# Out-degree count of a four-layer GNN kernel: one-hots stored in column pairs, with the operands of the counting matmuls exchanged

## The chip, the cores and the metric

The kernel runs on one NeuronCore of a Trainium2 chip. The metric is the device time of one execution in microseconds; the time of a version is the median of several executions.

## What is computed

Four graph layers run over 6250 nodes with 256 features and 100,000 edges (`src`, `dst`, with `dst` sorted). The change touches one input of the first layer, the number of edges that leave each node:

```python
ones = jnp.ones((src.shape[0],), feats.dtype)
deg_out = jnp.clip(jax.ops.segment_sum(ones, src, num_segments=n), 1.0)
deg_in = jnp.clip(jax.ops.segment_sum(ones, dst, num_segments=n), 1.0)
h = feats * jax.lax.rsqrt(deg_out)[:, None]
m = jax.ops.segment_sum(h[src], dst, num_segments=n) * jax.lax.rsqrt(deg_in)[:, None]
```

Everything else (the mixture of experts, the other three layers, the norms and the output) is the same in both versions.

## The kernel before

`prepare` is the first stage. Node n is stored as lane n mod 125 of tile n // 125, so 6250 nodes are T = 50 tiles of P = 125 lanes. The edge list lies as 125 partitions of EC = 800 columns. `prepare` loads the ids, counts how many destinations lie below each tile bound (VectorE and ScalarE share that), and builds tables of windows in a long chain of small steps between VectorE and TensorE. Last comes the count of outgoing edges.

For that count `split_node` turns the source ids into a tile and a lane number, and L501 and L502 cast both to bf16. Then a loop runs over 800 columns in groups of COLS = 8, with two buffers (k = 0, 1) for each kind of one-hot, so it has 50 turns of two groups. For each group VectorE waits until TensorE has finished with the buffer (`s_used`), compares 8 columns of lane numbers with 0 to 124 (L508: 8 x 125 = 1000 results a partition) and 8 columns of tile numbers with 0 to 49 (L510: 400 results). TensorE waits for both (`s_hot`) and issues 8 matmuls (L555), each over the 125 partitions of one column, with the lane one-hot as the stationary operand (125 columns) and the tile one-hot streamed through it (50 columns). All 800 add up in one PSUM bank, `hist`, as lanes by tiles, so that L513 can take the maximum with 1 straight from it. Two matmuls with zeros open and close the sum (L549, L558).

`bc` inserts a dimension and repeats the operand over it. In the comparisons before, the repeated dimension of the id operand is the innermost one. Nothing in VectorE's queue stands behind L513 but the barrier at the end of the block, which all five engines pass together; `group_edges` (skipped for sorted destinations) and `load_windows` come after it. The block's transfers (copies of edge arrays by ScalarE's queue, zeros for the experts' rows and the load of `x` by SyncE's) are issued ahead of the loop and waited for at the end of the block.

Other lines that the prediction speaks of: L413 casts the counting row 0 to 124 to bf16 before the ids are used; L540 and L541 are f32 matmuls shortly ahead of the loop; L928 and L935 are f32 matmuls of a later stage, L1756 a bf16 matmul of the experts; L2160 turns a 50 x 125 f32 tile in a later stage. An f32 matmul appears in the trace as two passes.

Of the kernel before, what the change touches and what calls it, by code (L numbers as in the profile page):

```python
# [28 lines left out]
BF16 = mybir.dt.bfloat16  # L29
ALU = mybir.AluOpType  # L30
# [7 lines left out]
P = 125  # L38
T = N // P
# [111 lines left out]
def bc(ap, axis, shape):  # L151
    return ap.unsqueeze(axis).broadcast_to(shape)
# [130 lines left out]
def prepare(net, outb):  # L283

    a = net.a
    COLS = 8
    with net.phase("prep") as ph:
# [11 lines left out]
        middles, signs, s_sign = ph.sb("middles", [P, T]), ph.sb("signs", [P, T]), ph.sem("sign")  # L299
        s_float = ph.sem("float")  # L300
        tiles_bf, lanes_bf = ph.sb("tiles_bf", [P, EC], BF16), ph.sb("lanes_bf", [P, EC], BF16)
        iota_bf = ph.sb("iota_bf", [P, P], BF16)
        lane_hot = [ph.sb(f"lane_hot{k}", [P, COLS, P], BF16) for k in (0, 1)]
        tile_hot = [ph.sb(f"tile_hot{k}", [P, COLS, T], BF16) for k in (0, 1)]
        zero_bf = ph.sb("zero_bf", [P, P], BF16)
        CLEAR = 20
        zero, s_clear = ph.sb("zero", [P, CLEAR * D]), ph.sem("clear")
        bounds = ph.sb("bounds", [P, T])
# [24 lines left out]
        s_step, s_hot, s_used, s_hist = ph.sem("step"), ph.sem("hot"), ph.sem("used"), ph.sem("hist")  # L333
# [3 lines left out]
        hist, tile_h, first_h = net.bank[0], net.bank[1:3], net.bank[3:5]  # L337
# [3 lines left out]
        with ph.block() as block:  # L341
# [23 lines left out]
            def _(sp):  # L365
# [14 lines left out]
                sp.wait_ge(s_zero, 2)  # L380
                for g in range(2 * T // CLEAR):
                    for of in SPREAD:
                        sp.dma_start(outb[CLEAR * P * g:CLEAR * P * (g + 1), :].rearrange("(p r) d -> p (r d)", p=P)[of, :],
                                     zero[of, :]).then_inc(s_clear, 16)
                sp.wait_ge(s_b2_split, 5)
                for k in range(3):
                    sp.dma_start(net.b2_parts[k], b2_parts[k][:, :]).then_inc(s_clear, 16)
                sp.wait_ge(s_clear, 32 * (2 * T // CLEAR) + 48)
                sp.wait_ge(s_x, 32)
# [19 lines left out]
            def _(dve):  # L409
                step = Chain(dve, s_step)  # L410
                dve.memset(zero_bf[:, :], 0.0).then_inc(s_zero, 1)
                dve.wait_ge(s_const, 9)
                dve.tensor_copy(iota_bf[:, :], net.iota_i[0:P, 0:P])  # L413
                dve.tensor_scalar(middles[:, :], net.iota_i[0:P, 0:T], float(P), float(P) - 0.5, ALU.mult,
                                  ALU.add).then_inc(s_float, 1)
                step(dve.tensor_scalar(bounds[:, :], net.iota_i[0:P, 0:T], float(P), float(P), ALU.mult, ALU.add))
# [29 lines left out]
                for k in (0, 1):  # L446
                    of = slice(k * HALF, (k + 1) * HALF)
# [33 lines left out]
                for k in (0, 1):  # L481
                    of = slice(k * HALF, (k + 1) * HALF)
# [17 lines left out]
                split_node(step, dve, ids[0], tiles, lanes, whole)  # L500
                dve.tensor_copy(tiles_bf[:, :], tiles)  # L501
                step(dve.tensor_copy(lanes_bf[:, :], lanes))  # L502
                with dve.Fori(0, EC // COLS // 2) as g:
                    for k in (0, 1):

                        dve.wait_ge(s_used, 2 * g + 1 + k)
                        cols = ds(COLS * (2 * g + k), COLS)
                        dve.tensor_tensor(lane_hot[k][:, :, :], bc(lanes_bf[:, cols], 2, [P, COLS, P]),  # L508
                                          bc(iota_bf[:, :], 1, [P, COLS, P]), ALU.is_equal).then_inc(s_hot, 1)
                        dve.tensor_tensor(tile_hot[k][:, :, :], bc(tiles_bf[:, cols], 2, [P, COLS, T]),  # L510
                                          bc(iota_bf[:, 0:T], 1, [P, COLS, T]), ALU.is_equal).then_inc(s_hot, 1)
                dve.wait_ge(s_hist, 1)
                dve.tensor_scalar(net.deg_out[:, :], hist[0:P, 0:T], 1.0, None, ALU.max)  # L513

            @block.tensor
            def _(pe):
                pe.wait_ge(s_const, 9)
                pe.wait_ge(s_below, BY_SIGN + 3)
                pe.matmul(small[0:T, 0:1], count[:, :], net.ones[0:P, 0:1], start=True, stop=True).then_inc(s_cnt, 1)
                pe.matmul(small[0:1, 2:3], bad[:, :], net.ones[0:P, 0:1], start=True, stop=True).then_inc(s_cnt, 1)  # L520
                pe.matmul(small[0:T, 3:4], below[:, :], net.ones[0:P, 0:1], start=True, stop=True).then_inc(s_cnt, 1)
                pe.wait_ge(s_pairs, 1)
                pe.matmul(small[0:T, 1:2], net.tri[0:T, 0:T], col[:, 1:2], start=True, stop=True).then_inc(s_end, 1)
                pe.wait_ge(s_past, 1)
                for k in (0, 1):
                    of = past[:, k * HALF:(k + 1) * HALF]
                    pe.matmul(tile_h[k][0:1, 0:HALF], net.ones[0:T, 0:1], of, start=True, stop=True).then_inc(s_sum, 1)
                    pe.matmul(first_h[k][0:1, 0:HALF], col[:, 3:4], of, start=True, stop=True).then_inc(s_sum, 1)
                for g in range(GROUPS_W):
                    of = past[:, WG * g:WG * (g + 1)]  # L530
                    pe.matmul(by_window[0:WG, g:g + 1], of, col[:, 3:4], start=True, stop=True).then_inc(s_sum, 1)
                    pe.matmul(by_window[0:WG, GROUPS_W + g:GROUPS_W + g + 1], of, net.ones[0:T, 0:1],
                              start=True, stop=True).then_inc(s_sum, 1)
                pe.wait_ge(s_pair, 4)
                pe.matmul(small[0:T, 4:5], net.tri[0:T, 0:T], pairs_of[:, :], start=True, stop=True).then_inc(s_pair_end, 1)
                pe.matmul(net.bank[7][:, 0:GATES], net.ones[0:T, 0:Q], gate_in[:, :], start=True, stop=True).then_inc(s_pair_sum, 1)
                pe.wait_ge(s_pair_past, 1)
                for k in (0, 1):
                    of = past[:, k * HALF:(k + 1) * HALF]
                    pe.matmul(tile_h[k][:, 0:HALF], net.ones[0:T, 0:Q], of, start=True, stop=True).then_inc(s_pair_sum, 1)  # L540
                    pe.matmul(first_h[k][:, 0:HALF], skips_bc[:, :], of, start=True, stop=True).then_inc(s_pair_sum, 1)  # L541
                for g in range(GROUPS_W):
                    of, at = past[:, WG * g:WG * (g + 1)], 2 * GROUPS_W + g
                    pe.matmul(by_window[0:WG, at:at + 1], of, skips[:, :], start=True, stop=True).then_inc(s_pair_sum, 1)
                    pe.matmul(by_window[0:WG, GROUPS_W + at:GROUPS_W + at + 1], of, net.ones[0:T, 0:1],
                              start=True, stop=True).then_inc(s_pair_sum, 1)
                pe.wait_ge(s_zero, 2)

                pe.matmul(hist[0:P, 0:T], zero_bf[:, :], zero_bf[:, 0:T], start=True, stop=False,  # L549
                          skip_group_check=True).then_inc(s_used, 2)  # L550
                with pe.Fori(0, EC // COLS // 2) as g:
                    for k in (0, 1):
                        pe.wait_ge(s_hot, 4 * g + 2 + 2 * k)
                        for j in range(COLS):
                            mm = pe.matmul(hist[0:P, 0:T], lane_hot[k][:, j, :], tile_hot[k][:, j, :],  # L555
                                           start=False, stop=False, skip_group_check=True)
                        mm.then_inc(s_used, 1)
                pe.matmul(hist[0:P, 0:T], zero_bf[:, :], zero_bf[:, 0:T], start=False, stop=True,  # L558
                          skip_group_check=True).then_inc(s_hist, 1)


def group_edges(net):
# [1439 lines left out]
def gnn_kernel(nc, a, out):  # L2002
    with ExitStack() as ctx:
# [3 lines left out]
        tokens, outb = dram(nc, "tokens", [N, D]), dram(nc, "expert_rows", [2 * N + TOK_ROWS, D])  # L2007
        kept_hots = dram(nc, "kept_hots", [WINDOWS // BLOCK, Q, BLOCK * HOT_W])
        prepare(net, outb)
        group_edges(net)  # L2010
        load_windows(net)
# [200 lines left out]
```

## Time and profile before

| | us |
|---|---|
| median of 3 runs | 5718.02 (5711.95 to 5721.78) |
| the profiled execution | 5698.77 |
| its span, first to last instruction | 5696.9 |
| loop that counts outgoing edges | 160.7 (89.5 to 250.2) |

| engine | busy us of the span |
|---|---|
| TensorE matmuls | 4532.4 (80%) |
| TensorE weight loads | 3568.8 (63%) |
| VectorE | 3783.9 (66%) |
| GpSimd | 3599.6 (63%) |
| ScalarE | 1946.3 (34%) |

The profile shows one execution. Its page cuts the span into 40 slices of 142 us; a digit is the busy share of an engine in tenths. Other views group instructions by line and shape, list who waited for whom, give the instructions in order of time, or sum up a chosen window. PE is TensorE's matmuls, PEld its loads of the stationary operand, DVE is VectorE, ACT ScalarE, POOL GpSimd, SP SyncE. The "granted clock" is the share of TensorE's full clock that was recorded for a stretch. In a row of the timeline the first number is the start and the second the length, both in us; a merged row covers several instructions, whose number stands at its end.

### The profile page before, as it was taken

Reading aid. Unit: us, or ns where it says so; the run is one execution under the profiler, and the core shown is the slowest. Engines: PE = TensorE matmul, PEld = TensorE weight load, DVE = VectorE, ACT = ScalarE, POOL = GpSimd, SP = SyncE. Lnnn points to the kernel's source line nnn. Section 1 sums busy time; section 2 is a strip of 40 time slices with the busy share of each in tenths; the row PEclk is TensorE's granted clock in tenths of the full one; section 3 lists DMA queues with packets and bytes.
Section 4 is the critical chain, followed back from the end, with each engine's and each line's share of the span. In section 5 each row is a group of like instructions: output and inputs, shape, how many; then the busy total and the mean of one; then the engine's idle time right before and its main releaser. Section 6 shows DMA issues by size and latency. Waiting matters only on the chain. (4 is left out here: it accounts for less than half of the span.)

```text
span 5696.9 us, 103950 instructions
## 1 busy us (share of the span) xinstructions
PE 4532.4 (80%) x22391; PEld 3568.8 (63%) x22391; DVE 3783.9 (66%) x11700; ACT 1946.3 (34%) x6091; POOL 3599.6 (63%) x3930
## 2 busy tenths in 40 slices
PE   4577877786599996777777776676666799999998
PEld 3455555565399995555555554454333688888887
DVE  7846666667712126655555556666776799999997
ACT  1052222222022222422222252221000777777774
POOL 0147777776166661477777747777776377777771
PEclk9998899988799998999889988888777899999998
DMA  6045555554299996455555536666554388888884
GB/s 184 24 114 147 149 150 150 150 153 114 70 341 340 337 337 165 117 147 150 150 152 151 153 109 197 202 201 195 161 161 153 110 260 259 259 260 260 259 259 99
DMA packets 688908, 1046.77 MB, mean 184 GB/s; under 512 B 210427, under 2 KB 532825, under 8 KB 687664
## 3 DMA queue, kind: packets, MB, share of 16 engines
q0 software_dynamic: 174048, 461.21, 29.6%
q1 hardware_dynamic: 270449, 411.16, 22.7%
q10 hardware_dynamic: 243904, 168.82, 9.6%
q8 instruction: 174, 2.85, 0.2%
q14 instruction: 333, 2.73, 0.2%
HBM read 809.10 MB, written 237.32 MB: 184 GB/s over the span
## 5 line engine op out<-in xcount | busy, mean ns | idle before, releaser
L847 POOL DMA_INDIRECT agg_msg<-table,src_c x2346 | 2224.7, 948 | 714.3 <-issue 692.7
L955 PE MATMUL bank<-agg_msg,agg_hot 128*125 x4992 | 1667.0, 447 | 728.6 <-SPq L1050 529.7
L955 PEld LDWEIGHTS bank<-agg_msg,agg_hot 128*125 128x125 f32 x4992 | 1003.4, 216 | 1296.3 <-issue 1138.2
L873 DVE TENSOR_TENSOR acc<-acc,bank 125x256 f32 x2496 | 1048.6, 420 | 738.6 <-PE bank L955 713.5
L1932 POOL DMA_INDIRECT tp_src<-table,tp_idx x832 | 805.9, 969 | 299.2 <-issue 250.3
L1946 ACT ACTIVATE tp_hots<-tp_hot,tp_weight 128x125 f32<-128x125 f32 x2496 | 813.8, 390 | 276.7 <-PE bank L1963 235.4
L855 DVE TENSOR_SCALAR agg_hot<-iota_i,dst_p 128x126 f32<-128x126 f32 x2496 | 775.3, 312 | 52.9 <-PEq L1110 29.2
L1963 PEld LDWEIGHTS bank<-tp_msg,tp_hots 128*125 128x125 f32 x4992 | 679.8, 189 | 47.6
L1963 PE MATMUL bank<-tp_msg,tp_hots 128*125 128x128 f32 x4992 | 684.6, 274 | 0.0
L1997 DVE TENSOR_TENSOR acc<-acc,bank 125x512 f32 x832 | 612.7, 736 | 2.6 <-issue 1.3
L983 ACT ACTIVATE agg_made<-bank,agg_made 128x128 f32<-128x128 f32 x786 | 289.0, 368 | 858.9 <-PE bank L935 812.8
L1959 PE MATMUL bank<-tp_msg,tp_hot 128*125 128x256 f32 x1664 | 558.6, 418 | 28.6 <-DVE tp_msg L1984 27.2
L1984 DVE TENSOR_TENSOR tp_msg<-tp_weight,tp_src 128x384 f32<-128x384 f32 x832 | 505.9, 608 | 0.0
L935 PE MATMUL bank<-agg_fc,agg_hid 128*128 128x256 f32 x1572 | 493.3, 397 | 8.2 <-ACT agg_made L984 8.2
L974 ACT ACTIVATE agg_hid<-bank 128x384 f32<-128x384 f32 x262 | 128.7, 491 | 958.5 <-PE bank L928 945.9
L1793 DVE COPY ffn_res<-bank 128x256 f32<-128x256 f32 x162 | 68.8, 425 | 501.9 <-DMA expert_rows<-ffn_res,moe_row_of_place 461.4
L935 PEld LDWEIGHTS bank<-agg_fc,agg_hid 128*128 128x128 f32 x1572 | 316.8, 202 | 64.2 <-issue 11.8
L872 DVE TENSOR_TENSOR deg_in<-deg_in,bank 125x1 f32 x832 | 130.2, 156 | 334.1 <-PE bank L955 313.0
L1706 POOL DMA_INDIRECT ffn_rows<-tokens,moe_token_of x162 | 157.8, 974 | 281.6 <-issue 149.0
L1769 ACT ACTIVATE ffn_hid<-bank,ffn_b 128x128 f32<-128x128 f32 x648 | 185.2, 368 | 437.9 <-PE bank L1745 433.8
L1745 PE MATMUL bank<-ffn_cols,acc 128*128 128x128 f32 x2592 | 318.9, 276 | 6.1 <-DVE ffn_cols L1786 3.2
L1959 PEld LDWEIGHTS bank<-tp_msg,tp_hot 128*125 128x125 f32 x1664 | 245.3, 186 | 121.4 <-issue 39.6
(365 smaller groups left out, 5624.2 us busy)
## 6 DMA issues: line engine op xcount, KB each, us to landing
tp_weight<-edge_rows SPq DMA_DIRECT2D x832, 130.0 KB
edge_rows<-agg_made ACTq DMA_DIRECT2D x262, 390.0 KB, 3.6
acc<-in_L_w_laid_dram SPq DMA_DIRECT2D x162, 512.0 KB
acc<-in_L_gnn_w_dram SPq DMA_DIRECT2D x162, 512.0 KB
kept_hots<-acc ACTq DMA_DIRECT2D x208, 252.0 KB, 2.8
tp_hot<-kept_hots SPq DMA_DIRECT2D x208, 252.0 KB
agg_msg<-table,src_c POOLq DMA_INDIRECT x2346, 3.0
table<-tab_out SPq DMA_DIRECT2D x40, 560.0 KB
```

The lines of the kernel that those rows point to most:

```text
L847: pool.indirect_dma_start(out=msg[:, c % RING_C, 0:D], out_offset=None, in_=table[:, :], in_offset=bass.IndirectOffsetOnAxis(ap=net.src_c[ ...
L855: dve.tensor_scalar(hot[p % HOTS][:, :], net.iota_i[:, 0:HOT_W], net.dst_p[:, p:p + 1], None, ALU.is_equal).then_inc(s_hot, 1)
L873: dve.tensor_tensor(row, row, bank[0:P, 0:D], ALU.add).then_inc(s_add, 1)
L935: pe.matmul(wb[n % 2][:, 0:4 * MUL], hid[j % 2][:, c * Q:(c + 1) * Q], fc2[:, :, :].rearrange("p b n -> p (b n)"), start=True, stop=True). ...
L955: pe.matmul(net.bank[w % BANKS][0:P, 0:sums], hot[w % HOTS][:, 0:P], node_row(msg, slots[w]), start=True, stop=True).then_inc(s_sum, 1)
L1745: mm = pe.matmul(hidden[b % 2][:, j * Q:(j + 1) * Q], w1[b % R][:, c, j * Q:(j + 1) * Q], cols[b % 2][:, c, :], start=(c == 0), stop=(c == ...
L1932: pool.indirect_dma_start(out=src[w % R][:, :], out_offset=None, in_=table[:, :], in_offset=bass.IndirectOffsetOnAxis(ap=idx[w // WPI % 2] ...
L1946: ins = act.activation(hots[w % RM][:, c, :], hot[w // BLOCK % RB][:, w % BLOCK, 0:P], ACT.Copy, scale=weight[w % RW][:, 4 * MUL + 1 + c:4 ...
L1959: pe.matmul(out[:, 0:4, :], hot[w // BLOCK % RB][:, w % BLOCK, 0:P], m[:, 0:4, :], start=True, stop=False, skip_group_check=True)
L1963: mm = pe.matmul(out[:, 4 + c:8:3 - c, :], hots[w % RM][:, c, :], m[:, 4:6 + c:1 + c, :], start=False, stop=(c == 2), skip_group_check=True)
L1984: dve.tensor_tensor(quad, bc(wv[:, 2:4, :], 2, [Q, 2, 3, MUL]), bc(sv[:, 1:4, :], 1, [Q, 2, 3, MUL]), ALU.mult).then_inc(s_msg, 1)
L1997: dve.tensor_tensor(row, row, banks[w % len(banks)][0:P, :], ALU.add).then_inc(s_add, 1)
```

## The change

The one-hots are stored in pairs of columns: element order in a buffer is (pair of columns, node number, which of the two), in place of (column, node number). The iota row to compare with holds each number twice, and the ids are read as pairs, repeated over the middle dimension. The matmuls take one column of a pair, so both of their operands step by two bf16 elements. The tile one-hot becomes the stationary operand (50 columns) and the lane one-hot is streamed (125 columns), so the sum in PSUM is tiles by lanes. After the loop VectorE copies it to SBUF, TensorE transposes it once into another part of the bank, and the maximum is taken from there.

```diff
-        iota_bf = ph.sb("iota_bf", [P, P], BF16)
-        lane_hot = [ph.sb(f"lane_hot{k}", [P, COLS, P], BF16) for k in (0, 1)]
-        tile_hot = [ph.sb(f"tile_hot{k}", [P, COLS, T], BF16) for k in (0, 1)]
+        iota_bf = ph.sb("iota_bf", [P, P, 2], BF16)
+        lane_hot = [ph.sb(f"lane_hot{k}", [P, COLS // 2, P, 2], BF16) for k in (0, 1)]
+        tile_hot = [ph.sb(f"tile_hot{k}", [P, COLS // 2, T, 2], BF16) for k in (0, 1)]
         zero_bf = ph.sb("zero_bf", [P, P], BF16)
+        by_tile, s_by_tile = ph.sb("by_tile", [T, P]), ph.sem("by_tile")
...
-                dve.tensor_copy(iota_bf[:, :], net.iota_i[0:P, 0:P])
+                dve.tensor_copy(iota_bf[:, :, :], bc(net.iota_i[0:P, 0:P], 2, [P, P, 2]))
...
+                def one_hots(hot, of, cols, size):
+                    pairs = of[:, cols].rearrange("p (c two) -> p c two", two=2)
+                    return dve.tensor_tensor(hot[:, :, :, :], bc(pairs, 2, [P, COLS // 2, size, 2]),
+                                             bc(iota_bf[:, 0:size, :], 1, [P, COLS // 2, size, 2]), ALU.is_equal)
+
                 with dve.Fori(0, EC // COLS // 2) as g:
                     for k in (0, 1):
 
                         dve.wait_ge(s_used, 2 * g + 1 + k)
                         cols = ds(COLS * (2 * g + k), COLS)
-                        dve.tensor_tensor(lane_hot[k][:, :, :], bc(lanes_bf[:, cols], 2, [P, COLS, P]),
-                                          bc(iota_bf[:, :], 1, [P, COLS, P]), ALU.is_equal).then_inc(s_hot, 1)
-                        dve.tensor_tensor(tile_hot[k][:, :, :], bc(tiles_bf[:, cols], 2, [P, COLS, T]),
-                                          bc(iota_bf[:, 0:T], 1, [P, COLS, T]), ALU.is_equal).then_inc(s_hot, 1)
+                        one_hots(lane_hot[k], lanes_bf, cols, P).then_inc(s_hot, 1)
+                        one_hots(tile_hot[k], tiles_bf, cols, T).then_inc(s_hot, 1)
                 dve.wait_ge(s_hist, 1)
-                dve.tensor_scalar(net.deg_out[:, :], hist[0:P, 0:T], 1.0, None, ALU.max)
+                dve.tensor_copy(by_tile[:, :], hist[0:T, 0:P]).then_inc(s_by_tile, 1)
+                dve.wait_ge(s_hist, 2)
+                dve.tensor_scalar(net.deg_out[:, :], hist[0:P, P:P + T], 1.0, None, ALU.max)
...
-                pe.matmul(hist[0:P, 0:T], zero_bf[:, :], zero_bf[:, 0:T], start=True, stop=False,
+                pe.matmul(hist[0:T, 0:P], zero_bf[:, 0:T], zero_bf[:, :], start=True, stop=False,
                           skip_group_check=True).then_inc(s_used, 2)
...
-                            mm = pe.matmul(hist[0:P, 0:T], lane_hot[k][:, j, :], tile_hot[k][:, j, :],
+                            mm = pe.matmul(hist[0:T, 0:P], tile_hot[k][:, j // 2, :, j % 2], lane_hot[k][:, j // 2, :, j % 2],
                                            start=False, stop=False, skip_group_check=True)
...
-                pe.matmul(hist[0:P, 0:T], zero_bf[:, :], zero_bf[:, 0:T], start=False, stop=True,
+                pe.matmul(hist[0:T, 0:P], zero_bf[:, 0:T], zero_bf[:, :], start=False, stop=True,
                           skip_group_check=True).then_inc(s_hist, 1)
+                pe.wait_ge(s_by_tile, 1)
+                pe.transpose(hist[0:P, P:P + T], by_tile[:, :], net.ident[0:T, 0:T]).then_inc(s_hist, 1)
```

## Rows read from the trace of the kernel before

**Rows 1.** The page's 40 slices, VectorE's busy tenths.
```profile
DVE  7846666667712126655555556666776799999997
```

**Rows 2.** Windows: length; busy PE, PEld, DVE, ACT, POOL; granted clock, DMA share, GB/s.
```profile
89.50:250.20 160.70, 104.75 (x801) 92.67 (x801) 159.67 (x200) 0.00 (x0) 0.00 (x0) 1.00 0.01 4
110.00:250.00 140.00, 91.97 (x703) 81.35 (x704) 139.22 (x175) 0.00 (x0) 0.00 (x0) 1.00 0.00 0
```

**Rows 3.** Groups by shape, 89.5 to 250: busy us, mean ns | idle before, releaser.
```profile
L508 DVE TENSOR_TENSOR prep_lane_hot<-prep_lanes_bf,prep_iota_bf 125x1000 bf16<-125x1000 bf16 x100 | 124.1, 1241 | 0.4 <-DVE prep_lanes_bf L502 0.4
L555 PE MATMUL bank<-prep_tile_hot,prep_lane_hot 125*125 125x50 bf16 x799 | 104.8, 284 | 74.4 <-DVE prep_tile_hot L510 74.4
...
L510 DVE TENSOR_TENSOR prep_tile_hot<-prep_tiles_bf,prep_iota_bf 125x400 bf16<-125x400 bf16 x100 | 61.7, 617 | 0.0
```

**Rows 4.** Who waited for whom, 89.5 to 250: us, times, longest.
```profile
PE bank L555 <- DVE prep_tile_hot L510: 74.4, 100, 20.2
```

**Rows 5.** Timeline, end of the id split and start of the loop.
```profile
84.44 0.99 DVE L277 SCALAR_TENSOR_TENSOR acc<-acc 125x800 f32<-125x800 f32 x1
85.47 0.58 DVE L278 TENSOR_SCALAR acc<-acc 125x800 f32<-125x800 f32 x1
86.08 0.99 DVE L279 TENSOR_TENSOR acc<-acc 125x800 f32<-125x800 f32 x1
...
89.55 1.20 DVE L508 TENSOR_TENSOR prep_lane_hot<-prep_lanes_bf,prep_iota_bf 125x1000 bf16<-125x1000 bf16 x1 [0.35 <-DVE prep_lanes_bf L502]
90.67 0.57 DVE L510 TENSOR_TENSOR prep_tile_hot<-prep_tiles_bf,prep_iota_bf 125x400 bf16<-125x400 bf16 x1
91.15 1.19 DVE L508 TENSOR_TENSOR prep_lane_hot<-prep_lanes_bf,prep_iota_bf 125x1000 bf16<-125x1000 bf16 x1
...
91.29 1.05 PE L555 MATMUL bank<-prep_tile_hot,prep_lane_hot 125*125 125x50 bf16 x8 [20.25 <-DVE prep_tile_hot L510]
```

**Rows 6.** Timeline, end of the loop and first work behind the barrier.
```profile
250.15 0.28 PE L558 MATMUL bank<-prep_zero_bf 125*125 125x50 bf16 x1
250.47 0.21 DVE L513 TENSOR_SCALAR deg_out<-bank 125x50 f32<-125x50 f32 x1 [1.24 <-PE bank L558]
...
253.65 1.20 POOL L705 DMA_INDIRECT windows_got_p<-edges,first_edge_p  x1 [246.06 <-ACTq L701]
```

**Rows 7.** Windows, two stretches of the later message stage, columns as in rows 2.
```profile
388.50:391.50 3.00, 3.00 (x8) 2.00 (x7) 1.30 (x6) 0.49 (x1) 2.27 (x3) 0.50 0.41 112
...
374.80:388.00 13.20, 10.52 (x48) 8.47 (x46) 10.79 (x44) 3.98 (x14) 10.08 (x11) 1.00 0.57 162
```

**Rows 8.** One line's instructions, 388.5 to 391.5: length ns least/median/most, starts, form.
```profile
L928 PE MATMUL bank<-agg_scal,agg_fc x2: 844/844/844, 388.5 to 389.1; 128*128 128x384 f32 x2
```

**Rows 9.** Timeline of TensorE, f32 matmuls ahead of the loop.
```profile
59.52 1.75 PE L540 MATMUL bank<-acc,ones 50*128 50x416 f32 x2
61.07 1.59 PE L541 MATMUL bank<-acc,prep_skips_bc 50*128 50x416 f32 x2
62.46 1.59 PE L540 MATMUL bank<-acc,ones 50*128 50x416 f32 x2
...
65.23 0.38 PE L544 MATMUL bank<-prep_skips,acc 50*104 50x1 f32 x2
```

**Rows 10.** Groups by shape, 374.8 to 388.0.
```profile
L935 PE MATMUL bank<-agg_fc,agg_hid 128*128 128x256 f32 x12 | 3.6, 385 | 0.0
```

**Rows 11.** Instructions of L508 (its wait) and of L510, whole run.
```profile
L508 DVEq FUSED_REGOPS  x100: 57/57/72, 89.4 to 247.2; - x100
...
L510 DVE TENSOR_TENSOR prep_tile_hot<-prep_tiles_bf,prep_iota_bf x100: 569/619/665, 90.7 to 248.6; 125x400 bf16<-125x400 bf16 x100
```

**Rows 12.** Timeline, the cast of the counting row.
```profile
7.62 0.23 DVE L413 CAST prep_iota_bf<-iota_i 125x125 bf16<-125x125 f32 x1 [6.44 <-POOL tri L361]
```

**Rows 13.** Instructions of L2160, whole run.
```profile
L2160 PE MATMUL bank<-ident,attr_rows x1: 442/442/442, 4410.7 to 4410.7; 50*125 50x50 f32 x1
```

**Rows 14.** Instructions of L1756, whole run.
```profile
L1756 PE MATMUL bank<-ffn_b,ffn_ones x162: 272/273/273, 1556.1 to 2178.1; 128*128 128x256 bf16 x162
```

## The prediction, made before the change was run

> **What bounds the kernel now.** I began with the page's 40 slices, to place the stage that the diff touches. It lies in slices 1 and 2 of 142 us each, where VectorE's digits are 7 and 8 [rows 1]. The windows then bound it: from 89.5 to 250.2 us, 160.7 us long, VectorE is busy 159.67 us, ScalarE and GpSimd do nothing, and from 110 us on DMA moves nothing either [rows 2]. So a loop of 100 groups of 8 edge columns runs there alone, at 1.60 us a group. The groups by shape say what is in it: 100 lane comparisons, 100 tile comparisons and 800 matmuls [rows 3]. The waits say who is late: TensorE waits 100 times for the tile one-hot of L510, 74.4 us in all, and VectorE never waits for TensorE [rows 4]. VectorE sets the pace, with 1.11 us from lane to tile comparison (90.67 less 89.55) and 0.48 us from there to the next lane comparison (91.15 less 90.67) [rows 5]. Behind the loop stands a barrier: GpSimd's next work, at 253.65, has waited 246 us for it [rows 6]. Every microsecond taken from the loop comes off the span, and the transfers that ran beside its start are over by 110 us, so they still fit ahead of a loop that ended at 180.
>
> **The comparisons, part by part.** A loop's elements are the same in number, 1000 and 400 bf16. They take 1000/0.96 = 1042 ns and 417 ns at one a clock, which with 1.11 and 0.48 us leaves 0.07 us fixed for each. The clock of 0.96 GHz is itself from rows: two-source f32 operations on 800 elements start 1.03 us apart, one-source ones 0.61 [rows 5]; the 0.42 us between them is 400 elements' time, so the one-source form does two elements a clock and the two-source form one. All two-source rows of this trace, the bf16 comparisons among them, go at one a clock. In the comparison of before, the id operand repeats one 2-byte element 125 or 50 times; in the new layout each operand's innermost run is two neighbouring bf16 elements, so one 4-byte fetch can serve two results. No row has this form. Bounds: nothing gained (1.11 and 0.48), or two a clock: 0.521 + 0.07 = 0.59 and 0.208 + 0.07 = 0.28 us. I take the second: the one-source rows show an engine that doubles its rate, and of what could keep the comparison from it the changed layout takes away the one thing that I can see, the innermost repeat. VectorE's own work is then 0.87 us a group.
>
> The Trainium skill, "VectorE: DVE Perf Modes", section "What auto-detection actually checks", says that two packed 16-bit elements go through at once when every tensor is 16-bit with an innermost step of one, and that an operation with two tensors can reach no more than this doubling. By it the old form is at one a clock, as its rows show, and the new one at 0.87 us.
>
> **The matmuls.** Which clock they run at must be read with care. The granted clock is printed as 1.00 over this stretch [rows 2], but lengths speak against it. In a stretch granted 0.50 the 384-column f32 passes last 844 ns [rows 7, 8]. Ahead of the loop, where 1.00 is printed as well, the f32 passes of 416 columns start 1.39 us apart by twos (61.07 to 62.46), which is 1.67 ns a column, two cycles of 1.2 GHz [rows 9]; truly granted 1.00, a 256-column f32 pass lasts just 385 ns in all, less than its columns' 427 ns at that rate [rows 7, 10]. So TensorE works at 1.2 GHz here. The loop's eight matmuls take 1.05 us [rows 5]; less the 0.284 us of the last, seven steps of 0.11 us remain [rows 3]: the time in which 125 stationary columns go in at 1.2 GHz (104 ns), with 50 streamed columns (42 ns) hidden behind them. The change swaps the two: 50 stationary columns and 125 streamed. At 1.2 GHz the longer one is again 104 ns, so TensorE gains nothing: eight in 1.05 us. At 2.4 GHz the step would be some 0.06 us and the eight 0.62 us. The two-element distance of both operands I cost at nothing; its price if that is wrong is a rival below.
>
> **What is late next.** With VectorE at 0.87 us and TensorE at 0.11 x 8 = 0.86, neither is clearly the bound; the return trip through the two buffers is. A buffer's lane comparison waits until the matmuls on it two groups back are done. The trip: lane comparison 0.59; from the tile comparison's start to the first matmul 0.62 us now (90.67 to 91.29), of which 0.208 goes, so 0.41; eight matmuls 1.05; then 0.04 us for VectorE to notice (the pattern of 250.43 to 250.47 [rows 6]) and 0.12 us from its wait to its start, bounded above by the 0.2 us between the rounded first wait and comparison of L508 [rows 11]. Sum 0.59 + 0.41 + 1.05 + 0.16 = 2.21 us for two groups, 1.11 us each. In the kernel before the same trip is 1.11 + 0.62 + 1.05 + 0.16 = 2.94 us against 3.19 us of comparisons, which is why nobody sees it. The loop becomes 100 x 1.11 = 111 us in place of 160.7: 49.7 us less.
>
> **The small parts.** The doubled iota (250 elements for 125) adds 0.13 to 0.26 us to a 0.23 us cast ahead of VectorE's first count [rows 12]; nothing covers it if the ids have landed, so 0.15. The turn at the end is new: a copy of 125 columns out of PSUM (0.21 us for 50 now [rows 6], so about 0.3), a two-pass transpose of just this shape (0.44 us [rows 13]), and two hand-overs of 0.05. All of it stands between loop and barrier: 0.8 us, at most 1.2. Behind the waiting maximum on VectorE nothing is queued but the barrier. The opening and closing zero matmuls change shape and stay one each, 0.1 us of difference at most. Sum: 49.7 - 0.15 - 0.8 = 48.7, some 48 us less. The profiled execution, 5698.8 us with a span of 5696.9, would be 5651; it is 0.3% under the median of 5718.0, which I take as the base: **5670 us**.
>
> **Rivals.** *A, the clock rises.* TensorE streams 50 columns a matmul now and waits half its time; after the change it streams 125 in nearly the same time and waits a fifth of it. If this takes it to 2.4 GHz, the trip is 0.59 + 0.41 + 0.62 + 0.16 = 1.78 us, 0.89 a group, hardly over VectorE's 0.87; the loop is 89 us plus some 2 us before the rise: 70 us less and 5649. For it: dense stretches later in the trace run at full clock [rows 7]. Against it: 5.7 us of f32 matmuls without a pause on 50 rows, from 59.52 to 65.23, ran at 1.2 GHz to their end [rows 9], so streaming alone does not do it where part of the array is used, and the new stationary operand fills 50 of 128 columns. The Trainium skill, "TensorE: Matmul & The Clock Gate", section "What's actually happening", has it that the low clock is the default and that sustained activity releases it; taken plainly it speaks for A and 5649.
>
> *B, no doubling.* If the pairs leave the comparison at one element a clock (broadcast dimensions of a two-source operand may not qualify), the loop keeps 1.60 us a group and only the turn is added: 5719.
>
> *C, slower.* Every f32 pass streams at two cycles a column (1.67 ns at 1.2 GHz, above), while a bf16 pass of 256 neighbouring columns takes 273 ns where the f32 one takes 385 [rows 10, 14], 112 ns or about one 2.4 GHz cycle a column less. If those two cycles are owed to the distance of 4 bytes between elements and not to the type, the new operands, 4 bytes apart, pay them too: 0.21 us a matmul at 1.2 GHz, 1.71 us for eight plus some 0.07 between groups, 1.78 a group. TensorE is then the bound whatever VectorE does, and the loop takes 178 us: 18 us more, 5737. It decides from a step of 0.2 us, and only while the clock stays low; at 2.4 GHz the same fault gives about 1.1 us a group and A is back at the forecast. Against it: the type explains the rows as well.
>
> **How the numbers follow.** The forecast, doubling with the clock low, 0.45. A, 0.38. B, 0.08. C, 0.06. The last 0.03 is some middle: a comparison between one and two a clock. The forecast's own bounds are 1.07 to 1.20 us a group (hand-over 0.1 to 0.25, growing lag of the tile one-hot: its length goes from 569 to 665 ns over the loop [rows 11]), 5666 to 5680; A's are 5643 to 5657. The range takes in both and some 4 us of spread between medians, 5641 to 5684, and leaves out B and C and half of the middle, under 0.2. A measurement of this kernel can tell about 0.2%, 11 us. Faster by more than that: 0.86; within it, B and part of the middle: 0.08; slower: 0.06.
>
> **What would show it.** L508's successor should begin its tile comparison 0.59 us after the lane one, and 1.1 if B holds. VectorE should show a new wait of some 0.24 us a group for TensorE, about 24 us in all, in place of TensorE's 74; under A almost none. The eight matmuls' time tells the clock: 1.05 us, 0.62 under A, 1.8 under C. Between the last matmul and the maximum there should be 0.8 us more. What makes the number wrong is first of all the clock, by 21 us, and then the lag from comparison to matmul, which I can only carry over from a loop in which VectorE never stopped.

## The result and the profile after

The changed kernel takes 5652.5 us (median of four, 5630.8 to 5660.4) beside 5717.4 of the kernel before: a ratio of 0.988 with a 95% interval of 0.985 to 0.991, 64.9 us less. The forecast was 5670, 48 us less; the time is nearer to rival A's 5649. The profiled execution has a span of 5629.2 us, 67.7 less than before.

The timeline of the loop once it runs evenly, in the changed kernel (its L507 is both comparisons, its L562 the matmul); these rows answer to [rows 5]:

```profile
110.78 0.68 DVE L507 TENSOR_TENSOR prep_lane_hot<-prep_lanes_bf,prep_iota_bf 125x1000 bf16<-125x1000 bf16 x1
...
111.37 0.36 DVE L507 TENSOR_TENSOR prep_tile_hot<-prep_tiles_bf,prep_iota_bf 125x400 bf16<-125x400 bf16 x1
111.67 0.68 DVE L507 TENSOR_TENSOR prep_lane_hot<-prep_lanes_bf,prep_iota_bf 125x1000 bf16<-125x1000 bf16 x1
...
111.79 0.65 PE L562 MATMUL bank<-prep_lane_hot,prep_tile_hot 125*50 125x125 bf16 x8 [0.27 <-DVE prep_tile_hot L507]
112.27 0.36 DVE L507 TENSOR_TENSOR prep_tile_hot<-prep_tiles_bf,prep_iota_bf 125x400 bf16<-125x400 bf16 x1
112.58 0.68 DVE L507 TENSOR_TENSOR prep_lane_hot<-prep_lanes_bf,prep_iota_bf 125x1000 bf16<-125x1000 bf16 x1
```

One trip can be followed here: lane comparison to tile comparison 0.59 us, to the first matmul 0.42, eight matmuls 0.65, and 0.14 to the lane comparison that takes the same buffer again: 1.80 us for two groups, 0.90 a group, where it was 1.60. Eight matmuls took 1.05 us before. They still do at the start of this loop, as TensorE's timeline shows:

```profile
92.95 1.90 PE L562 MATMUL bank<-prep_lane_hot,prep_tile_hot 125*50 125x125 bf16 x16 [0.29 <-DVE prep_tile_hot L507]
95.14 1.90 PE L562 MATMUL bank<-prep_lane_hot,prep_tile_hot 125*50 125x125 bf16 x16 [0.29 <-DVE prep_tile_hot L507]
...
97.34 0.65 PE L562 MATMUL bank<-prep_lane_hot,prep_tile_hot 125*50 125x125 bf16 x8 [0.29 <-DVE prep_tile_hot L507]
98.20 0.66 PE L562 MATMUL bank<-prep_lane_hot,prep_tile_hot 125*50 125x125 bf16 x8 [0.22 <-DVE prep_tile_hot L507]
```

Up to 97 us two groups go in 1.90 us without a pause, by 2.19 us from pair to pair (92.95 to 95.14): 1.10 a group, the low clock of the forecast. From there on eight take 0.65 us: TensorE went from 1.2 to 2.4 GHz seven microseconds into the loop. The first change of level that this trace records stands at 97 us too; before it the column of the granted clock prints 1.00 whatever the level. The windows show the level again behind the loop, where TensorE has little to do and the mean granted clock is 0.56 (columns as in rows 2):

```profile
110.00:160.00 50.00, 36.06 (x445) 26.66 (x446) 50.00 (x111) 0.00 (x0) 0.00 (x0) 1.00 0.00 0
180.80:226.00 45.20, 10.57 (x57) 8.17 (x55) 17.56 (x78) 5.43 (x12) 23.53 (x17) 0.56 0.28 81
```

The end of the loop, which answers to [rows 6]:

```profile
181.89 0.22 PE L565 MATMUL bank<-prep_zero_bf 125*50 125x125 bf16 x1
182.14 0.28 DVE L518 COPY prep_by_tile<-bank 50x125 f32<-50x125 f32 x1 [0.80 <-PE bank L565]
...
182.48 0.31 PE L568 MATMUL bank<-ident,prep_by_tile 50*125 50x50 f32 x1 [0.37 <-DVE prep_by_tile L518]
182.82 0.21 DVE L520 TENSOR_SCALAR deg_out<-bank 125x50 f32<-125x50 f32 x1 [0.40 <-PE bank L568]
```

From the first lane comparison (89.75) to the maximum (182.82) are 93.1 us; before, 160.9 (89.55 to 250.47). That is 67.8 us less, and the rest of the span is the same in the two profiled executions: 5696.9 - 160.9 = 5536.0 and 5629.2 - 93.1 = 5536.1. The gain is the loop's. That the rest agrees to 0.1 us is chance: in the profiled executions of the kernels below it is 1 to 39 us longer, and in seven of these nine 11 to 15 us of that arise in one place, the end of the first passing of messages at about 1350 to 1400 us, whatever their loop is; why was not pursued. The experiments below are therefore compared by the loop in the trace, and by the ratio where several runs were timed.

### The profile page after: what moved, and what is told of

The parts are those of the page before. It is cut to its first block and busy times, and to the rows that moved or that the text cites. A ratio compares the mean times of both kernels' runs of the same rounds, so it can differ in the third digit from the quotient of the medians.

```text
span 5629.2 us, 103953 instructions
## 1 busy us (share of the span) xinstructions
PE 4489.1 (80%) x22392; PEld 3522.4 (63%) x22392; DVE 3716.0 (66%) x11701; ACT 1944.2 (35%) x6091; POOL 3600.5 (64%) x3930
## 5 line engine op out<-in xcount | busy, mean ns | idle before, releaser
L2006 DVE TENSOR_TENSOR acc<-acc,bank 125x512 f32 x832 | 560.3, 673 | 1.6 <-issue 0.5
L1993 DVE TENSOR_TENSOR tp_msg<-tp_weight,tp_src 128x384 f32<-128x384 f32 x832 | 453.1, 545 | 0.0
```

Of the source, the lines that this page charges most:

```text
L1993: dve.tensor_tensor(quad, bc(wv[:, 2:4, :], 2, [Q, 2, 3, MUL]), bc(sv[:, 1:4, :], 1, [Q, 2, 3, MUL]), ALU.mult).then_inc(s_msg, 1)
L2006: dve.tensor_tensor(row, row, banks[w % len(banks)][0:P, :], ALU.add).then_inc(s_add, 1)
```

## The experiments

In each table row "loop" is the time from the first lane comparison to the maximum, "group" the mean distance of lane comparisons over the whole loop; both are read from the timeline. "High from" is where matmuls become short.

| run | loop us | group us | eight matmuls us | clock in the loop | ratio to before (95%) |
|---|---|---|---|---|---|
| before | 160.9 | 1.59 | 1.05 | low | 1 |
| the change | 93.1 | 0.92 (0.90 once high) | 0.65 | high from 97 us | 0.988 (0.985 to 0.991) |
| the change again | 92.7 | 0.91 (0.90 once high) | 0.65 | high from 95 us | 0.988 (0.986 to 0.990) |
| pairs only | 111.2 | 1.10 | 1.92 for 16 | low | 0.992 (0.990 to 0.994) |
| exchange only | 161.7 | 1.60 | 1.04 | low | 1.000 (0.998 to 1.001) |
| f32 counting row | 161.7 | 1.60 | 1.03 | low | 1.000 (0.999 to 1.002) |
| lanes as both operands | 95.3 | 0.94 (0.93 once high) | 0.70 | high from 99 us | one run, 5660.4 us |
| 50 rows | 117.9 | 1.16 | 1.16 | low | one run, 5681.9 us |
| four buffers | 88.2 | 0.87 | 0.65 | high from 94 us | 0.988 (0.986 to 0.990) |
| pairs only, four buffers | 88.0 | 0.87 | no pause | low | 0.988 (0.985 to 0.991) |
| 16 columns in a group | 82.7 | 1.61 for 16 (1.60 once high) | 1.11 for 16 | high from 96 us | 0.988 (0.986 to 0.990) |

**The two halves of the change, one at a time.** First the pairs without the exchange:

```diff
-                dve.tensor_copy(by_tile[:, :], hist[0:T, 0:P]).then_inc(s_by_tile, 1)
-                dve.wait_ge(s_hist, 2)
-                dve.tensor_scalar(net.deg_out[:, :], hist[0:P, P:P + T], 1.0, None, ALU.max)
+                dve.tensor_scalar(net.deg_out[:, :], hist[0:P, 0:T], 1.0, None, ALU.max)
...
-                            mm = pe.matmul(hist[0:T, 0:P], tile_hot[k][:, j // 2, :, j % 2], lane_hot[k][:, j // 2, :, j % 2],
+                            mm = pe.matmul(hist[0:P, 0:T], lane_hot[k][:, j // 2, :, j % 2], tile_hot[k][:, j // 2, :, j % 2],
...
```

> The one-hots lie in pairs, the operands of the matmul stay as they were: 125 stationary columns, 50 streamed, no turn at the end. Theory P (the pairs speed the comparisons, and it is the 125 streamed columns of the exchange that bring TensorE to its higher clock): comparisons at two a clock, clock low, eight matmuls 1.05 us, so the trip through the two buffers sets 1.11 us a group, a loop of 111 us and 49 us less than before: 5668 beside a before of 5717. Rival Q (the denser loop alone lifts the clock, whichever operand streams): eight matmuls 0.65 us, 0.90 us a group, a loop of 91 us and 5649, a microsecond better than the full change. Rival R (the exchange is what matters to VectorE as well): 1.60 us a group and 5717.

It took 5674.6 us beside 5722.7. Its timeline is the forecast's trip, term for term (L560 is its matmul):

```profile
129.48 0.68 DVE L507 TENSOR_TENSOR prep_lane_hot<-prep_lanes_bf,prep_iota_bf 125x1000 bf16<-125x1000 bf16 x1 [0.38 <-PE bank L560]
130.08 0.36 DVE L507 TENSOR_TENSOR prep_tile_hot<-prep_tiles_bf,prep_iota_bf 125x400 bf16<-125x400 bf16 x1
...
130.49 1.92 PE L560 MATMUL bank<-prep_tile_hot,prep_lane_hot 125*125 125x50 bf16 x16 [0.29 <-DVE prep_tile_hot L507]
...
131.69 0.68 DVE L507 TENSOR_TENSOR prep_lane_hot<-prep_lanes_bf,prep_iota_bf 125x1000 bf16<-125x1000 bf16 x1 [0.39 <-PE bank L560]
```

0.60 to the tile comparison, 0.41 to the first matmul, and 1.20 from there until VectorE may write the buffer again: 2.21 us for two groups. VectorE now waits for TensorE, in the waits from 89.5 us on:

```profile
PE bank L560 <- DVE prep_tile_hot L507: 33.7, 50, 19.5
DVE prep_lane_hot L507 <- PE bank L560: 18.8, 49, 0.4
```

The clock stayed low here, as P had it, and Q falls. The pairs alone bring 49.7 us of loop, and the exchange the other 18.1. Now the exchange alone, with the old layout (`tile_hot[k][:, j, :]` as the stationary operand, `lane_hot[k][:, j, :]` streamed, and the turn):

```diff
-                            mm = pe.matmul(hist[0:P, 0:T], lane_hot[k][:, j, :], tile_hot[k][:, j, :],
+                            mm = pe.matmul(hist[0:T, 0:P], tile_hot[k][:, j, :], lane_hot[k][:, j, :],
...
```

> The operands are exchanged and the sum is turned at the end; the one-hots stay in the old layout. Theory P: VectorE still compares one element a clock and sets 1.60 us a group; the turn adds 0.8 us: 5718, no difference that can be measured, even where the clock rises. The matmuls of a group take 1.05 us at the low clock and 0.65 us at the high one, which tells whether 125 streamed columns in each 1.60 us are enough to lift it; I expect not. Rival R (the exchange speeds the loop by itself): below 5700.

5719.4 us beside 5722.7, a ratio of 1.000. The loop is 0.8 us longer, the turn; the comparisons keep 1.60 us, and TensorE stays low though it streams 125 columns, with eight matmuls in 1.04 us:

```profile
119.90 1.19 DVE L509 TENSOR_TENSOR prep_lane_hot<-prep_lanes_bf,prep_iota_bf 125x1000 bf16<-125x1000 bf16 x1
...
120.04 1.04 PE L558 MATMUL bank<-prep_lane_hot,prep_tile_hot 125*50 125x125 bf16 x8 [0.56 <-DVE prep_tile_hot L511]
...
121.49 1.20 DVE L509 TENSOR_TENSOR prep_lane_hot<-prep_lanes_bf,prep_iota_bf 125x1000 bf16<-125x1000 bf16 x1
```

By itself this half is worth nothing: what it brings in the full change it brings because the pairs have made the groups short.

**What doubles the comparisons.** The changed kernel, with the counting row in f32:

```diff
-        iota_bf = ph.sb("iota_bf", [P, P, 2], BF16)
+        iota_bf = ph.sb("iota_bf", [P, P, 2])
```

> As the changed kernel, but the row of numbers that the ids are compared with is kept in f32 and not in bf16; layout, pairs, matmuls and turn are the same. Theory P (the doubled rate needs two 2-byte elements in each 4-byte fetch of every operand): 1.11 us from lane to tile comparison and 0.49 back, 1.60 us a group, a loop of 160 us: 5718. Rival S (it is the innermost repeat of the id operand that held the old form at one a clock, and two neighbouring elements of any type free it): 0.59 and 0.28 us, 0.90 us a group, 5652.

```profile
120.08 1.19 DVE L507 TENSOR_TENSOR prep_lane_hot<-prep_lanes_bf,prep_iota_bf 125x1000 bf16<-125x1000 f32 x1
...
120.22 1.03 PE L562 MATMUL bank<-prep_lane_hot,prep_tile_hot 125*50 125x125 bf16 x8 [0.56 <-DVE prep_tile_hot L507]
121.19 0.57 DVE L507 TENSOR_TENSOR prep_tile_hot<-prep_tiles_bf,prep_iota_bf 125x400 bf16<-125x400 f32 x1
121.67 1.19 DVE L507 TENSOR_TENSOR prep_lane_hot<-prep_lanes_bf,prep_iota_bf 125x1000 bf16<-125x1000 f32 x1
```

With one operand in f32 the comparison is back at 1.11 us (120.08 to 121.19) and the group at 1.59: S falls. The neighbouring pair is needed (exchange only keeps bf16 throughout and has 1.60), and so is a 2-byte counting row. What a wider id or result would do was not run.

**Where the clock rises.** The forecast held it low, since f32 passes on 50 rows without a pause had stayed there and the new stationary operand fills only 50 columns. Two runs take these apart. Pairs only, with the lane one-hot streamed through itself, 125 columns against 125 (the sum is then not the count, and the turn is left out):

```diff
-                            mm = pe.matmul(hist[0:P, 0:T], lane_hot[k][:, j // 2, :, j % 2], tile_hot[k][:, j // 2, :, j % 2],
+                            mm = pe.matmul(hist[0:P, 0:P], lane_hot[k][:, j // 2, :, j % 2], lane_hot[k][:, j // 2, :, j % 2],
```

> Pairs, and the lane one-hot as both operands of each matmul: 125 stationary columns and 125 streamed, no turn; the sum that comes of it is not the count, which is left out. Against the run with pairs alone only the streamed operand differs. Theory P (the streamed columns lift the clock, whatever lies in the array): eight matmuls 0.65 us and 0.90 us a group. Rival W (the exchange lifted it because the stationary operand became smaller): clock low, 1.05 us for eight, 1.10 us a group.

and the changed kernel over 50 of the 125 partitions in seven of eight matmuls:

```diff
-                            mm = pe.matmul(hist[0:T, 0:P], tile_hot[k][:, j // 2, :, j % 2], lane_hot[k][:, j // 2, :, j % 2],
+                            mm = pe.matmul(hist[0:T, 0:P], tile_hot[k][0:T if j else P, j // 2, :, j % 2], lane_hot[k][0:T if j else P, j // 2, :, j % 2],
```

> The changed kernel, but seven of eight matmuls contract over 50 of the 125 partitions; the edges of the other 75 partitions are left out of the count there. Columns, streamed and stationary, are those of the changed kernel. Theory X (the clock follows how much of the array the stream crosses, as the f32 passes on 50 rows ahead of the loop suggested): clock low, 1.05 us for eight matmuls, 1.10 us a group, loop 111 us. Rival Y (only the stream counts, and those f32 passes stayed low for another reason): 0.65 us and 0.90 us a group.

The first rose at 99 us: until then 16 matmuls took 1.98 us and began 2.27 us apart, and after it eight took 0.70 (0.93 us a group, where 0.90 was expected).

```profile
93.04 1.98 PE L560 MATMUL bank<-prep_lane_hot 125*125 125x125 bf16 x16 [0.29 <-DVE prep_tile_hot L507]
95.31 1.98 PE L560 MATMUL bank<-prep_lane_hot 125*125 125x125 bf16 x16 [0.29 <-DVE prep_tile_hot L507]
...
131.40 0.70 PE L560 MATMUL bank<-prep_lane_hot 125*125 125x125 bf16 x8 [0.28 <-DVE prep_tile_hot L507]
```

The second did not, by its groups from 110 to 150 us:

```profile
L562 PE MATMUL bank<-prep_lane_hot,prep_tile_hot 50*50 50x125 bf16 x243 | 32.3, 304 | 0.0
...
L562 PE MATMUL bank<-prep_lane_hot,prep_tile_hot 125*50 125x125 bf16 x35 | 10.6, 302 | 1.0
```

A matmul lasts 302 to 304 ns there on average, as it does in the changed kernel before its clock rises (the first row below, from 96.74 us), and not the 228 ns of that kernel's mean over the loop (the second row, by its groups):

```profile
96.74 0.31 PE L562 MATMUL bank<-prep_lane_hot,prep_tile_hot 125*50 125x125 bf16 x1
```

```profile
L562 PE MATMUL bank<-prep_lane_hot,prep_tile_hot 125*50 125x125 bf16 x800 | 66.9, 228 | 43.9 <-DVE prep_tile_hot L507 43.9
```

So, at 125 rows and 125 stationary columns, the run that streamed 50 columns stayed low (pairs only) and the one that streamed 125 rose. W falls, since the clock rose with 125 stationary columns as it did with 50. X holds as far as rows go, and fails as far as it spoke of the array as a whole: with streamed and stationary columns the same, TensorE rose in the run of 125 rows and not in that of 50.

One thing besides the rows differs in the 50-row run. Where the row count changes, twice a group, a matmul starts 0.23 us after its neighbour, not 0.10 us, so TensorE has other pauses, and the groups are 1.16 us long where 1.10 was expected. These pauses are hardly the reason why it stayed low: two of its groups begin 2.31 us apart (92.08 to 94.39), and in the run with the lanes as both operands they began 2.27 us apart before the rise.

```profile
92.08 0.68 DVE L507 TENSOR_TENSOR prep_lane_hot<-prep_lanes_bf,prep_iota_bf 125x1000 bf16<-125x1000 bf16 x1 [0.49 <-PE bank L562]
...
94.39 0.68 DVE L507 TENSOR_TENSOR prep_lane_hot<-prep_lanes_bf,prep_iota_bf 125x1000 bf16<-125x1000 bf16 x1 [0.27 <-PE bank L562]
```

The trace of the kernel before has a second pair. Its f32 passes on 50 rows stayed low for 5.7 us without a pause [rows 9]; f32 passes on 125 and 128 rows, behind the loop, were long at their start (290 us) and nearly half as long from 296 us on:

```profile
292.50 1.92 PE L2021 MATMUL bank<-tab_w,acc 128*125 128x256 f32 x4
...
294.62 1.82 PE L2021 MATMUL bank<-tab_w,acc 128*125 128x256 f32 x4
...
296.50 1.03 PE L2021 MATMUL bank<-tab_w,acc 128*125 128x256 f32 x4
```

These passes differ in their columns too, so they support the reading and do not settle it; no run with 50 rows in all eight matmuls was made.

**What sets 0.90 us a group.** Four buffers in place of two (the loops run over `range(4)`, with the semaphores' counts to match):

```diff
-        lane_hot = [ph.sb(f"lane_hot{k}", [P, COLS // 2, P, 2], BF16) for k in (0, 1)]
+        lane_hot = [ph.sb(f"lane_hot{k}", [P, COLS // 2, P, 2], BF16) for k in range(4)]
...
-                        dve.wait_ge(s_used, 2 * g + 1 + k)
-                        cols = ds(COLS * (2 * g + k), COLS)
+                        dve.wait_ge(s_used, 4 * g + 1 + k)
+                        cols = ds(COLS * (4 * g + k), COLS)
```

> The changed kernel with four buffers for each kind of one-hot in place of two. Theory T: the trip has room, VectorE compares without a stop at 0.87 us a group, loop 88 us for 92, ratio 0.9874, 3 to 4 us better than the changed kernel and too little for the clock on the wall, so read from the loop in the trace. Rival V (the 0.90 us a group are VectorE's own, its sequencer or its fixed cost): the group stays at 0.90.

```profile
130.50 0.67 DVE L507 TENSOR_TENSOR prep_lane_hot<-prep_lanes_bf,prep_iota_bf 125x1000 bf16<-125x1000 bf16 x1
...
131.09 0.36 DVE L507 TENSOR_TENSOR prep_tile_hot<-prep_tiles_bf,prep_iota_bf 125x400 bf16<-125x400 bf16 x1
131.37 0.67 DVE L507 TENSOR_TENSOR prep_lane_hot<-prep_lanes_bf,prep_iota_bf 125x1000 bf16<-125x1000 bf16 x1
```

0.87 us a group, the forecast's figure for VectorE without a stop, and a loop of 88.2 us. The ratio cannot show 4 us. The same four buffers with the operands not exchanged are the sharper test (its diff is that of pairs only and this one together):

> Pairs, the operands not exchanged, no turn, but four buffers for each kind of one-hot. Theory T (at the low clock it is the trip through two buffers, not TensorE's rate, that costs the pairs-alone kernel its 1.10 us a group): with room in the buffers TensorE works without a stop, 8 x 0.107 = 0.86 us and some 0.05 between groups, beside VectorE's 0.87: 0.87 to 0.92 us a group, loop 88 to 93 us, as short as that of the full change although the clock stays low; some 68 us less than before, ratio 0.988. Rival Z (TensorE at the low clock is itself the bound, with its waits and first loads): 1.05 us a group or more, ratio 0.991.

Its windows from 110 to 150 us, and its waits from 89.5 to 180 us:

```profile
110.00:150.00 40.00, 40.00 (x372) 40.00 (x372) 40.00 (x93) 0.00 (x0) 0.00 (x0) 1.00 0.00 0
```

```profile
PE bank L560 <- DVE prep_tile_hot L507: 19.5, 1, 19.5
```

```profile
129.78 3.43 PE L560 MATMUL bank<-prep_tile_hot,prep_lane_hot 125*125 125x50 bf16 x30
```

TensorE and VectorE are both busy without a gap (the one wait is that for the first group), and 372 matmuls in 40 us are 0.107 us each. So the clock is low: at the high level even matmuls that load and stream 125 columns take 0.70 us for eight (above), and TensorE would have waited in each group. The record of the clock bears it out. Behind the loop, where the changed kernel's mean is 0.56, this trace prints 1.00, since its first recorded change of level comes at 223 us and there was no fall to record:

```profile
180.00:222.00 42.00, 10.02 (x44) 8.09 (x45) 17.30 (x78) 6.12 (x14) 24.49 (x17) 1.00 0.30 87
```

The loop takes 88.0 us: 5 us less than the full change, with neither exchange nor turn. Z falls. At 0.86 us of TensorE for 0.87 of VectorE nothing is left to spare, but nothing is lost. The exchange was worth 18 us only because two buffers made the trip the bound.

**Longer groups** (`COLS = 16`), a version that the above points to:

```diff
-    COLS = 8
+    COLS = 16
```

> The changed kernel with 16 columns in a group (COLS = 16), so 50 groups. Theory T (the trip through the two buffers sets 0.90 us a group and VectorE's fixed 0.07 us for each comparison the rest): comparisons of 1.11 and 0.49 us, the trip 1.11 + 0.62 + 1.11 + 0.16 = 3.0 us for two groups, under VectorE's 3.2, so VectorE sets 1.60 us for 16 columns; loop 82 us for 92, 10 us less than the changed kernel, 76 less than before: ratio 0.9867. Rival U (TensorE's side sets the pace: waits, branch and first load of each group): nothing is gained from longer groups beyond a microsecond or two, ratio 0.988.

```profile
128.94 1.19 DVE L507 TENSOR_TENSOR prep_lane_hot<-prep_lanes_bf,prep_iota_bf 125x2000 bf16<-125x2000 bf16 x1
...
130.05 0.57 DVE L507 TENSOR_TENSOR prep_tile_hot<-prep_tiles_bf,prep_iota_bf 125x800 bf16<-125x800 bf16 x1
130.54 1.19 DVE L507 TENSOR_TENSOR prep_lane_hot<-prep_lanes_bf,prep_iota_bf 125x2000 bf16<-125x2000 bf16 x1
130.67 1.11 PE L562 MATMUL bank<-prep_lane_hot,prep_tile_hot 125*50 125x125 bf16 x16 [0.47 <-DVE prep_tile_hot L507]
```

1.60 us for 16 columns (128.94 to 130.54), a loop of 82.7 us, 10 less than the change: as T had it. The median of whole executions is 5644.8 beside 5716.5, 71.7 us less (pairs only with four buffers: 5648.2 beside 5722.2, 74.0 less); the intervals, 0.986 to 0.990 and 0.985 to 0.991, part neither from the change. Groups of 40 columns, of which a loop of 80 us was expected, could not be run: the block's zeros need 20,480 bytes a partition, and 8,076 were left.

The changed kernel again gave what was expected of it:

> The changed kernel again, on the same chip as the three others, to have its time and its loop beside theirs: 65 us less than before, 5652, the loop 92 us, the clock up within some 8 us of its start.

5657.2 us beside 5722.7, 65.5 less; loop 92.7 us.

## Why the prediction was right or wrong, by its steps

- **What bounds the loop, and that its gain is the span's:** right. The loop lost 67.8 us and the span 67.7; from so close an agreement nothing should be drawn, since the rest of the span moves by up to 39 us between executions.
- **The comparisons at two a clock, 0.59 and 0.28 us:** right; 0.59 and 0.28 to 0.30 were measured. The reason given, two neighbouring bf16 elements in place of a repeated one, has two halves, and both were needed: neighbours (exchange only) and the 2-byte type (f32 row). The Trainium skill ("VectorE: DVE Perf Modes", "What auto-detection actually checks") asks for both, 16-bit tensors throughout and an innermost step of one, and the runs agree: 1.11 us with one operand in f32, 0.59 with none.
- **Eight matmuls at the low clock still 1.05 us, and the trip of 2.21 us as the next bound:** right, and measured as such in pairs only (2.21) and in the first 7 us of the changed kernel (2.19). The expected wait of VectorE, 24 us, was 18.8 in pairs only; in the full change it was 1.1, the almost none of A.
- **The clock stays low: wrong,** and this is the step that failed. The forecast put 0.45 on it and 0.38 on the rise. It read the f32 passes on 50 rows [rows 9] as a sign that part of the array in use does not lift the clock, and counted the 50 stationary columns as such a part. The runs bore that sign out for rows and not for stationary columns: over 125 rows the clock rose with 50 stationary columns and with 125, over 50 rows it did not. With the rise the trip was 1.80 us against rival A's 1.78, the loop 93 against its 91, the time 5652.5 against its 5649. The Trainium skill, "TensorE: Matmul & The Clock Gate" ("What's actually happening"), has activity release the clock, and taken plainly it spoke for this outcome. Pairs only with four buffers does not agree with so plain a reading: TensorE was busy 40.00 of 40 us there and the clock stayed low, so the measurement decides.
- **The elements 4 bytes apart at no cost:** right. At the low clock eight matmuls take 1.03 us in the f32-row run, whose operands are spread so, and 1.04 in exchange only, whose elements are neighbours, where C had 1.7. At the high clock 0.65 us for eight leaves seven steps of 0.06 us; no run with neighbouring elements stands beside that. Neither C nor B occurred.
- **The small parts:** the counting row costs 0.41 us for 0.23 (0.15 more was taken, 0.20 came: the loop starts at 89.75 for 89.55), the turn 0.68 us (182.14 to 182.82) where 0.8 was taken; at the low clock, in exchange only, it was 0.81.

So the sum was short by one term, the eight matmuls: 1.05 us taken and 0.65 found. That is 0.4 us in two groups and 20 us in a hundred, less about 1 us before the rise and 0.7 us for the turn, which leaves the 18 us between pairs only and the full change.

The measured 5652.5 lies in the stated range of 5641 to 5684 because the range was drawn to take in A as well, and not because the forecast's own path occurred: the forecast's own bounds were 5666 to 5680. The ends of the range do not quite come out of its terms (1.20 us a group gives 5678 and not 5680, and 5643 less 4 is 5639 and not 5641); nothing hangs on that.

## What to carry to other kernels

The two-tensor comparison in bf16 ran at one element a clock while one operand repeated along the innermost dimension; laid out so that each operand has two bf16 neighbours innermost, it ran at two (1.11 to 0.59 us for 1000 elements), and the matmuls that read the pairs paid nothing for the stride (1.03 us for eight beside 1.04 at the low clock). When a producer becomes twice as fast, add up the whole trip through the buffers before looking at the consumer's rate: here two more buffers took 23.2 us off the loop of pairs only (111.2 to 88.0), and turning the matmul round 18.1. And before one counts on a matmul's time, one should read which clock it ran at from its own length, and ask what the change makes TensorE stream.

## What the runs showed of the hardware that was not expected

- TensorE at work without any pause for 80 us stayed at 1.2 GHz (pairs only, four buffers: 0.107 us a matmul, 50 columns streamed through 125 stationary ones), while TensorE with pauses between groups rose to 2.4 GHz (the change: 0.65 us for eight, 125 streamed columns).
- With the same columns the clock rose in the run of 125 rows (0.65 us for eight) and not in that of 50 (0.30 us a matmul, for 117 us), whose pauses differed a little. With 50 stationary columns and with 125 it rose alike (0.65 and 0.70 us for eight).
- The granted clock is printed as 1.00 for stretches whose matmuls last as at 1.2 GHz (110 to 150 us of pairs only with four buffers above, and [rows 2]); length and count told the clock there, not the column. The first change of level that a trace records stood where the lengths changed: at 97 us in the changed kernel, and only behind the loop, at 223 us, in pairs only with four buffers.
